# Layer norms moved to ScalarE, block division moved to GpSimd, moves split evenly between two queues, and the instruction order of a transformer block changed

### What does this kernel compute?

```python
x = x + attn(layernorm(x))     # 16 heads of 64, causal softmax, biases on q, k, v and out
x = x + ffn(layernorm(x))

def fp4_quant_dequant(x):      # blocks of 16 along the last dimension
    scale = max(max|block| / 6, 1e-12)
    xn = block / scale
    return nearest_of_grid(|xn|) * sign(xn) * scale   # grid 0 .5 1 1.5 2 3 4 6

def fp4_linear(x, w):
    return fp4_quant_dequant(x) @ fp4_quant_dequant(w).T

h = silu(fp4_linear(x, w_gate)) * fp4_linear(x, w_up)   # 128 -> 352
return fp4_linear(h, w_down)                            # 352 -> 128
```

### What was edited?

Both layer norms are applied on ScalarE in one pass, `Identity(scale * x + bias)` with the reciprocal root as scale and minus mean times root as bias; one small DVE instruction makes the bias (`x_bias`, `f_bias`). The division by the block scales goes to GpSimd as a `tensor_tensor` multiplication (`xq_units`, `hq_units`); DVE multiplies the small reciprocals by SHRINK instead (`xq4`, `hq4`). Each pair's moves are issued 8 from SP and 8 from ACT, where 3 stand ahead of the exponentials and 5 among and behind them. The residual buffer `x1` has three buffers, and its load is issued six slots earlier. The store is issued one slot after `output`. Both first loads of x go out first, and the first half of wq from ACT. For the last duo, steps 7 to 9 of both roundings are done on DVE (`xq_end`, `hq_end`). Leads and the order within a slot are changed on all engines.

```diff
-    SCORE, PT, MOVE, PV, VFIRST, OPROJ, RES, FIN = 22, 21, 20, 19, 22, 18, 11, 10
-    FSTAT, FX1, FX2, FXT, FUP, FH1, FH2, FH3, FH4, FHT, FY = 9, 8, 8, 7, 6, 5, 3, 2, 2, 0, -1
+    SCORE, PT, MOVE, PV, VFIRST, OPROJ, RES, FIN = 22, 21, 20, 19, 21, 18, 17, 10
+    FSTAT, FNORM, FX1, FX2, FXT, FUP, FH1, FH2, FH3, FH4, FHT, FY = 10, 9, 8, 7, 6, 5, 4, 3, 2, 1, 1, -1
...
-        x1 = sb("x1", [P, 2, NT, D])
+        x1 = sb("x1", [P, 3, NT, D])
...
 # TensorE, order in a slot
                 scores(0)
                 scores(1)
                 scores(2)
+                values()
                 gate_up(0)
+                project(1)
+                gate_up(1)
                 x_turn()
+                down()
+                oproj()
+                project(0)
+                xq_turn()
+                vproj()
                 fin()
-                values()
-                gate_up(1)
-                down()
                 hq_turn()
-                oproj()
-                project(1)
-                project(0)
-                vproj()
-                xq_turn()
...
 # SyncE
-                if b is not None:
+                for b in [0, 1] * (b == 0) + [b] * (b is not None and b > 1):
...
-                    load_half(wq_in, wq, 0, ld_q)
                     load_half(wk_in, wk, 0, ld_k)
...
-                    for d in range(3):
+                    for d in range(2):
...
-                    if 2 * (b - 1) > 0:
-                        sp.wait_ge(y_done, 2 * (b - 1))
+                    if b > 2:
+                        sp.wait_ge(y_done, 2 * (b - 2))
...
-                f = s.due_duo(FY)
+                f = s.due_duo(FY - 1)
...
 # GpSimd
+                def hq_units():
+                    if h1 is None:
+                        return
+                    pool.wait_ge(hq_rec, h1 + 1)
+                    if h1 > 1:
+                        pool.wait_ge(hq_set, h1 - 1)
+                    nc.gpsimd.tensor_tensor(blocks(hy[:, h1 % 2, :]), blocks(hh[:, h1 % 2, :]),
+                                            over_block(hr[:, h1 % 2, :], P, 2 * HBLK), ALU.mult).then_inc(hq_unit, 1)
...
                 hq7()
-                f_root()
-                x_root()
+                hq8()
                 normalise(0)
-                xq7()
-                hq8()
-                normalise(2)
                 hq9()
                 normalise(1)
+                xq7()
                 xq8()
                 xq9()
+                x_root()
+                hq_units()
+                normalise(2)
+                xq_units()
+                f_root()
...
 # ScalarE
                 if s.t == -LOAD:
+                    act.dma_start(wq_in[:, 0:NH // 2, :], wq[0:NH // 2].rearrange("h d k -> d h k")).then_inc(ld_q[0], 16)
...
+                def f_norm():
+                    if fc is None:
+                        return
+                    act.wait_ge(f_biased, fc + 1)
+                    if fc > 1:
+
+                        act.wait_ge(xq_unit, fc - 1)
+                    for j in range(2):
+                        last = nc.scalar.activation(fn[:, fc % 2, P * j:P * j + P], x1[:, fc // 2 % 3, 2 * (fc % 2) + j, :],
+                                                    ACT.Identity, bias=fbias[:, fc % 2, j:j + 1],
+                                                    scale=frstd[:, fc % 2, j:j + 1])
+                    last.then_inc(f_normed, 1)
...
-                move(0)
-                move(1)
-                move(2)
+                move(1, 2)
+                move(0, 2)
+                move(2, 3)
                 exp(0, 1)
                 exp(0, 0)
+                move(1, 3)
                 exp(1, 0)
+                move(2, 2)
+                exp(2, 0)
+                move(3, 2)
                 tanh(0)
+                take_z()
+                exp(1, 1)
+                tanh(1)
+                take_attn()
+                move(0, 3)
+                take_x()
                 exp(2, 1)
-                exp(1, 1)
+                keys()
+                move(3, 3)
+                f_norm()
+                queries()
+                take_xq()
+                take_v()
                 take_hq()
-                tanh(1)
-                exp(2, 0)
-                take_z()
-                take_attn()
-                take_x()
-                move(3)
-                keys()
-                queries()
-                take_v()
-                take_xq()
+                x_norm()
...
 # VectorE
+                def x_bias():
                     if b2 is None:
                         return
                     dve.wait_ge(x_rstd, b2 + 1)
...
+                    nc.vector.scalar_tensor_tensor(xbias[:, :], xmv[:, :, 0], -1.0, xrstd[:, :], ALU.mult,
+                                                   ALU.mult).then_inc(x_biased, 1)
...
                 def hq4():
                     if h1 is None:
                         return
-                    dve.wait_ge(hq_rec, h1 + 1)
-                    nc.vector.scalar_tensor_tensor(blocks(hy[:, h1 % 2, :]), blocks(hh[:, h1 % 2, :]), SHRINK,
-                                                   over_block(hr[:, h1 % 2, :], P, 2 * HBLK), ALU.mult,
-                                                   ALU.mult).then_inc(hq_unit, 1)
+                    dve.wait_ge(hq_inv, h1 + 1)
+                    nc.vector.tensor_scalar(hr[:, h1 % 2, :], hr[:, h1 % 2, :], SHRINK, None, ALU.mult).then_inc(hq_rec, 1)
...
+                def hq_end():
+
+                    if h2 != DUOS - 1:
+                        return
+                    dve.wait_ge(hq_step, h2 + 1)
+                    nc.vector.tensor_tensor(hy[:, h2 % 2, :], hy[:, h2 % 2, :], he[:, h2 % 2, :], ALU.add).then_inc(hq_last, 1)
+                    dve.wait_ge(hq_last, 1)
+                    nc.vector.tensor_tensor(hy[:, h2 % 2, :], hy[:, h2 % 2, :], he[:, h2 % 2, :], ALU.subtract).then_inc(hq_last, 1)
+                    dve.wait_ge(hq_last, 2)
+                    dve.wait_ge(ht_done[1], h2)
+                    nc.vector.tensor_tensor(hq[:, :, :].rearrange("p j (n k) -> p (j n) k", k=BLK), blocks(hy[:, h2 % 2, :]),
+                                            over_block(hs[:, h2 % 2, :], P, 2 * HBLK), ALU.mult).then_inc(hq_last, 1)
...
                 hq1()
-                f_stats1()
                 row_max(0, 1)
                 row_max(0, 0)
                 row_max(1, 0)
+                x_stat()
+                row_max(2, 0)
+                hq2()
                 row_max(2, 1)
+                hq3()
+                row_max(1, 1)
+                invert(0)
+                f_bias()
+                hq4()
+                turn(0)
+                swiglu1(0)
+                turn(1)
+                xq1()
+                swiglu2(0)
+                turn(2)
+                xq2()
+                swiglu1(1)
                 hq5()
-                f_norm()
-                row_max(1, 1)
-                xq1()
-                hq2()
-                row_max(2, 0)
-                xq2()
+                xq3()
+                invert(1)
+                xq5()
+                xq4()
                 hq6()
-                turn(1)
-                xq3()
-                x_norm()
-                turn(2)
-                swiglu1(0)
-                xq4()
-                hq3()
-                f_stats2()
+                residual()
+                f_stats1()
                 output()
-                invert(0)
-                turn(0)
-                swiglu1(1)
-                swiglu2(0)
-                xq5()
-                x_low()
-                residual()
-                invert(1)
-                swiglu2(1)
-                x_stat()
-                hq4()
                 xq6()
                 invert(2)
+                x_bias()
+                hq_end()
+                xq_end()
+                swiglu2(1)
+                x_low()
+                f_stats2()
```

More of the change, by code:

```diff
@@ L130, in preln_block_kernel @@
         x_loaded = [sem("x_loaded0"), sem("x_loaded1")]
-        res_loaded = [sem("res_loaded0"), sem("res_loaded1")]
+        res_loaded = [sem(f"res_loaded{n}") for n in range(3)]
         x_stats, x_rstd, x_normed = sem("x_stats"), sem("x_rstd"), sem("x_normed")
+        x_biased, f_biased = sem("x_biased"), sem("f_biased")
         xt_done, xhi_done, xlo_done = sem("xt_done"), sem("xhi_done"), sem("xlo_done")
@@ L478, in do @@
                 b, f, h = s.due(XSTAT, NB, NPAIR), s.due_duo(FSTAT), s.due(SCORE, PAIRS)
-                fb, h3, h4 = s.due_duo(FX2), s.due_duo(FH3), s.due_duo(FH4)
+                fa, fb, h1, h3, h4 = (s.due_duo(v) for v in (FX1, FX2, FH1, FH3, FH4))
                 def x_root():
@@ L595, in do @@
                 bx, bo = s.due(XT, NB, NPAIR), s.due(FIN + 1, NB, NPAIR)
-                fx, fu, fh = s.due_duo(FXT), s.due_duo(FUP), s.due_duo(FHT)
+                fc, fx, fu, fh = (s.due_duo(v) for v in (FNORM, FXT, FUP, FHT))
```

(41 more changed lines are left out.)

79 lines of the change are left out of this document (58 added, 21 removed).

### Where does the old version spend its time?

One profiled execution on the slowest core, in us unless ns is written; L12 is line 12 of the kernel. 1 busy time (PEld: TensorE's weight loads), 2 busy tenths in 40 slices (PEclk: granted clock), 3 DMA queues, 4 the chain that ended last, 5 costly groups with the idle time before them and its releaser, 6 DMA issues.

```text
span 1279.4 us, 34444 instructions
## 1 busy us (share of the span) xinstructions
PE 1199.7 (94%) x9610; PEld 845.8 (66%) x9610; DVE 1174.1 (92%) x3845; ACT 947.8 (74%) x2766; POOL 828.5 (65%) x1321
## 2 busy tenths in 40 slices
PE   6888999999999999999999999999999999999755
PEld 4555666676767677676767777767677676767544
DVE  5999899999999999999999999999999999999854
ACT  6766887787778778787877878787877778787411
POOL 2544456766667676666677766666776766767635
PEclk9998999999999999999999999999999999999976
DMA  4644656565556656556665655656565655656610
GB/s 100 155 125 123 162 150 165 143 163 146 144 153 160 161 148 158 152 144 161 156 157 151 159 144 148 162 149 168 145 160 142 154 154 150 162 145 161 164 36 17
DMA packets 132510, 185.35 MB, mean 145 GB/s; under 512 B 40328, under 2 KB 66784, under 8 KB 132320
## 3 DMA queue, kind: packets, MB, share of 16 engines
q1 hardware_dynamic: 107744, 141.17, 43.4%
q10 hardware_dynamic: 24576, 41.98, 13.0%
HBM read 11.04 MB, written 4.19 MB: 12 GB/s over the span
## 4 chain that ended last, share of the span: by engine, by line
PE 64%; DVE 11%; SPq 9%; issue 6%; ACT 6%; ACTq 1%; POOL 1%; DMA 1%; DVEq 1%; POOLq 0%
PE bank L250 17%; PE bank L266 16%; SPq L444 7%; PE bank L375 6%; PE bank L212 5%; PE bank L214 4%; PE bank L213 4%; PE bank L331 3%; ACT sc L604 3%; PE bank L361 3%; DVE sc L809 3%; PE bank L333 3%; DVE w_in L832 1%; ACTq L715 1%; DVE squares L832 1%
## 5 line engine op out<-in xcount | busy, mean ns | idle before, releaser
L604 ACT ACTIVATE sc<-sc,negmax 128x512 f32<-128x512 f32 (+3 forms) x1024 | 561.8, 550 | 226.2 <-DVE negmax L809 193.2
L507 POOL TENSOR_SCALAR sc<-sc,rinv 128x512 f32<-128x512 f32 (+3 forms) x1024 | 547.1, 553 | 254.4 <-DVE rinv L820 250.1
L809 DVE CUSTOM_DVE_ANT_0 sc<-bank,mask 128x512 f32<-128x512 f32 (+3 forms) x1024 | 437.8, 483 | 42.9 <-PE bank L250 25.3
L250 PE MATMUL bank<-k_sb,q_sb 64*128 64x512 f32 (+3 forms) x2048 | 316.6, 444 | 19.2 <-ACT zT L639 14.3
L266 PE MATMUL bank<-pT,v 128*64 128x128 f32 x5120 | 313.0, 278 | 21.2 <-DMA pT<-w_in 9.9
L266 PEld LDWEIGHTS bank<-pT,v 128*64 128x64 f32 x5120 | 282.0, 138 | 62.7 <-issue 56.4
L250 PEld LDWEIGHTS bank<-k_sb,q_sb 64*128 64x128 f32 x2048 | 169.6, 186 | 157.0 <-issue 117.2
L832 DVE STREAM_TRANSPOSE w_in<-sc 128x1024 f32<-128x1024 f32 (+1 forms) x192 | 198.2, 1042 | 7.6 <-POOL sc L507 7.6
L832 DVE STREAM_TRANSPOSE squares<-sc 128x1024 f32<-128x1024 f32 (+1 forms) x192 | 194.8, 1040 | 0.3 <-POOL sc L507 0.2
L604 ACT ACTIVATION_READ_ACCUMULATOR sc<-sc,negmax 128x1 f32 x1024 | 192.3, 188 | 0.0
L375 PE MATMUL bank<-zT,wo_sb 128*128 128x512 f32 x256 | 135.5, 611 | 0.0
(11 more groups left out here) (113 smaller groups left out, 1643.8 us busy)
## 6 DMA issues: line engine op xcount, KB each, us to landing
pT<-squares SPq DMA_DIRECT2D x768, 80.0 KB, 2.2
pT<-w_in SPq DMA_DIRECT2D x768, 80.0 KB, 2.2
pT<-squares ACTq DMA_DIRECT2D x256, 80.0 KB, 2.4
pT<-w_in ACTq DMA_DIRECT2D x256, 80.0 KB, 2.4
x_in<-ttn_normalized_resid_pre SPq DMA_DIRECT2D x16, 256.0 KB, 4.7
x<-ttn_normalized_resid_pre SPq DMA_DIRECT2D x16, 256.0 KB, 3.4
out_x<-y_out SPq DMA_DIRECT2D x32, 128.0 KB, 2.7
w_in<-in_L_attn_Qs SPq DMA_DIRECT2D x2, 256.0 KB, 4.2
```

The costliest lines, as they stand in the source:

```text
L250: last = nc.tensor.matmul(to[a][:, at:at + m], q_sb[rows, hs % 2, P * i:P * i + P], k_sb[rows, hs % 2, 0:m], start=True, stop=True)
L507: last = nc.gpsimd.tensor_scalar(p, p, rinv[:, h % 2, a, i:i + 1], 1.0, ALU.mult, ALU.mult)
L604: last = nc.scalar.activation(p, p, ACT.Exp, scale=-1.0, bias=negmax[:, he % 2, a, i:i + 1], accum_out=rsum[:, he % 2, a, i:i + 1])
L809: last = nc.vector.tensor_tensor_reduce(out=sc[:, h % 2, a, AT[i]:AT[i] + m], in0=bank_at[f"S{c}{a}", h][:, at:at + m], in1=mask[:, SEQ - ...
```

### How long did it take before?

| | |
|---|---|
| median of 3 runs | 1278.18 us (1277.7 to 1280.59) |
| the profiled execution | 1281.17 us |
| its span, first to last instruction | 1279.4 us |
| busy: PE, PEld, DVE, ACT, POOL | 94%, 66%, 92%, 74%, 65% |
| mean granted TensorE clock | 0.982 |
| DMA | 185.35 MB, mean 145 GB/s |

### What was expected?

TensorE was taken as the floor at 73.2 us a batch. Gains of 10.7 (middle), 2.8 + 1 (beginning) and 4 + 1 (end) sum to 19.5 us: 1278.2 - 19.5 = 1258.7 us; range 1246 to 1280.

### Faster or slower?

Run time went down by 1.5%.

The changed kernel takes 1258.47 us, median of 4 runs (1256.43 to 1258.82); its ratio to the kernel before (four runs, median 1278.18) is 0.9847, 95% interval 0.9829 to 0.9866: 1.5% faster. 1258.7 was predicted. The sum is nearly exact and its terms are not: the middle gave more than predicted, the beginning almost nothing. That they add up so well is luck.

A forecast was written before the change was run, and what follows sets the result against it.

The forecast's parts named there:

- The floor: Middle batches: TensorE's unchanged work needs at least 73.2 us a batch; the new order of blocks gains nothing.
- The idle time: Middle batches: 1.1 us a batch above the floor, from scores waiting for `take_z`; 0.3 left, 10.7 us gained in all.
- Nothing of this is on the path by itself: DVE's relief, net 68 us, some 4 a batch, only frees banks earlier so that the 1.1 us a batch goes.
- DVE idle at `residual` for `fin`: Sign of a wrong prediction: DVE idle at `residual`, which now waits for a `fin` late in TensorE's slot.
- The added costs: Normalisations add 36 us to ScalarE, small instructions 21 to DVE, divisions 64.6 to GpSimd; none sets the pace.
- ScalarE's issues: The five moves issued among ScalarE's exponentials cost nothing; cover gone, each costs up to 0.68 us.
- the rival that ScalarE becomes the limit: Exposed added issues on ScalarE lengthen middle batches to 75.5 us, total 1284.7, slower than before; chance 0.14.
- The beginning: First row maximum 2.8 us earlier, statistics of the second batch leaving DVE's path, plus 1 for `x_norm` of batch 1.
- The end: Last pair's moves, split between SP and ACT, gain 4 us; last duo's rounding on DVE gains 1.
- The strict lock: Descriptor generator serving one sequencer at a time: 16 issues take 8.3 us however split, and the end's gain is gone.
- the middle gives nothing: Rival: another wait as long replaces that for `take_z` in the middle; only the ends gain, 1269.4 us; chance 0.13.
- the last rival: TensorE isn't the floor: DVE's 67 or ACT's 71.5 us a batch is next, total 1232.7; chance 0.05.

The follow-up runs named there:

- 2: The changed kernel with norms and divisions back on DVE and moves 12 and 4, the new orders kept; 1281.54 us, ratio 1.0031.
- 5: The changed kernel with `gate_up(0)` ahead of `values` on TensorE, nothing else; 1264.39 us, ratio 0.9888.
- 8b: The kernel before with norms on ScalarE and the hidden rows' division on GpSimd, old orders except for these steps' places; 1281.76 us, ratio 1.0032.
- 3: The changed kernel with moves 12 from SP and 4 from ACT; 1264.73 us, ratio 0.9890.
- 10: The changed kernel with norms and divisions back on DVE, moves 8 and 8 and the new orders kept; 1270.59 us, ratio 0.9947.
- 11: The changed kernel with the second batch's x loaded behind the biases and the first batch's norm back on DVE; 1256.81 us, ratio 0.9847.
- 4: The changed kernel with steps 7 to 9 of the last duo's roundings back on GpSimd; 1258.64 us, ratio 0.9866.
- 1: The kernel before with only `take_z` moved earlier, in front of `exp(2, 1)`, on ScalarE; 1287.71 us, ratio 1.0070.

### Why was the prediction right in its sum, point by point?

**The sum: luck.** Against the 19.5 us taken, the profiled spans differ by 22.9: the middle gave 6.9 more than taken, the beginning 2.7 and the end 1.2 less, and 0.3 came where nothing was taken. The 3.0 us by which the profiled execution before lay above its median then bring 22.9 back to the 19.7 of the medians.

**The floor: wrong.** The step was "A gain is excluded, since every block is there as before". Busy time fell by 7.55 us, 0.58 a batch; 2 shows 5.3 of it from the orders alone, and 5 that moving one block back costs 6.3. So batches run at 72.8, below the 73.2 I had as the least. I had tested that blocks don't vary with the scores' 2.36 us in two slots, which says nothing of a block's neighbours.

**The idle time: right in size, wrong in its cause.** I left 0.3 of the 1.1 us a batch; 2.78 / 13 = 0.2 remained. But "Nothing of this is on the path by itself" fell: in 2 the order without relief gives 16.9 us of waits, in 8b the relief without the order 17.2. The order needs a second part: with relief and 12 and 4 moves the middle is 949.5 (3), with 8 and 8 moves and no relief 956.4 (10), with neither 965.0 (2). So the parts aren't additive. Why 8b waits longer for `take_z` than before isn't shown. The prediction's sign of being wrong, DVE idle at `residual` for `fin`, did appear, 14.6 us in 13 times, and no wait of TensorE followed. Together the middle gave 17.6 where 10.7 was taken, past the end of 14.6.

**The added costs: mis-sized, and hidden.** ScalarE's 128 normalisations are 54.5 us, not 36; DVE's small instructions 18.0 + 6.1 + 5.6 + 5.4 = 35.1, not 21 (inside the 43). In the batch shown DVE came to 67.8 (67 said), ScalarE to 62.1 (61), GpSimd to 54.2 (56). The mean of 564 ns for `f_bias` comes from GpSimd's instructions beside it, not from its columns. With TensorE at 72.8 none of it decides, as said.

**ScalarE's issues: right.** The rival that ScalarE becomes the limit needed 0.09 us from each added issue; 3, which gives four of ACT's eight back to SP, finds the middle 0.9 us longer, not shorter.

**The beginning: wrong.** 2.8 + 1 was taken; ahead of the middle 1.1 came: the first batch took 74.2 us for 73.7 before, the second 71.8 for 73.4. The granted clock in the second was 0.95 before and 1.00 after; 40 matmuls of `values` took 4.54 us in the stretch at 0.50, for 2.40 elsewhere, so not even that gain is surely the change's. The step that DVE "then had the statistics and four subtractions of weights to do" was right; what was left out is all that comes ahead of the scores: x landed 1.1 us later, and the first batch has nothing to hide its four normalisations, 1.65 us on ScalarE against 1.11 on DVE (11). The first projection ran at 12.99 instead of 11.37; it then took 5.37 us up to the scores, not 4.68, because its matmuls stayed at 0.63 us until 18.3 us instead of 15.1 (see the last section).

**The end: right in size, for other reasons in part.** 4 + 1 taken, 3.8 found. The last `values` start 2.5 us sooner behind the last `turn`; with the moves of before in the new kernel they start 3.5 later (3), so the 4 was near. The strict lock that the prediction weighed would have taken this away; SP's eight issues took 5.16 us with six of ACT's beside them, 4.16 us, where fourteen of 0.52 in a row would make 7.3. Another 2.1 came from the granted clock. What follows the last `values` takes 55.4 us instead of 53.6, so the 1 for the last duo's steps isn't seen; what they are worth is open (4).

**The rivals.** That the middle gives nothing, with DVE late for `values`, is nearly what the order alone does (2), which gives 1.2. By the Trainium skill ("Perfetto Trace Analysis", Identifying the Most-Contended Engine), TensorE, whose weight loads are busy 52.09 of 72.80 us, would have room and the last rival come true. The trace agrees in part: there was room, as the order alone took 5.3 us off the busy time (2). But the batch shown has PE busy for 72.80 of 72.80 while DVE needs 67.80 and ScalarE 62.10, and no wait is left in it: TensorE still sets the pace.

### What carries over to other kernels?

Split the pace-setter's time in a stretch of equal work into busy and idle: what an order does to the blocks and what it does to the waits then show apart, but for what looks like short waits counted as busy (1). A named wait is not its own cause: removed alone it moved on (1), and removed with the new order it left others of the same size (2), until DVE or SP had room as well. Before a small difference is read, look how far kernels with the same instructions there differ: 3.2 us in this middle. When parts are undone one at a time, undo two together before adding them up: 0.9, 1.8 and 1.6 us alone, none of them told from nothing, were 16.4 together.

### What did the runs show of the hardware?

The order of TensorE's blocks changes their cost: moving one block cost 6.3 us of busy time in thirteen batches (5). In the slot shown, `up` and the first matmul of k's projection take 0.83 us together when they follow each other, and 1.12 when `values` stands between.

A DVE instruction of two columns takes 0.10 to 0.14 us without GpSimd's additions and subtractions of 704 columns beside it, and 0.30 to 1.64 with one. An addition of 704 columns takes DVE 1.97 us beside GpSimd's product, and the subtraction behind it, without, 0.90.

In the first batch a projection's matmul of 512 columns takes 0.63 us, and 0.40 later. The windows give a granted clock of 1.00 there, but the trace's record of the clock begins only at 18.3 us (15.1 before), at full clock, and a stretch without a record counts as 1.00. Where the record begins, the matmuls become fast: the one at 17.84 takes 0.59, the next block is at full pace; before, the one at 14.95 takes 0.48 and the next 0.39. Run 10 has a stretch with a record of 0.50, 1.2 of 2.4 GHz, and the same kind of matmul takes 0.63 us in it:

```profile
27.30:30.50 3.20, 3.20 (x10) 2.62 (x9) 3.20 (x13) 3.20 (x13) 1.36 (x2) 0.50 0.00 0
```

```profile
28.46 0.63 PE L219 MATMUL bank<-x_hi,wq_lo 128*128 128x512 f32 x1
```

So the rows fit a beginning at the lower clock, which no record states; TensorE's later start, 10.46 us instead of 8.84 for `x_turn`, went with a later rise.
